# Wider exponentials in an attention loop, and split float32r down products in the feed-forward stage behind it

**Profile.** One profiled execution on the slowest core, in us unless ns is written; L12 is line 12 of the kernel. 1 busy time (PEld: TensorE's weight loads), 2 busy tenths in 40 slices (PEclk: granted clock), 3 DMA queues, 4 the chain that ended last, 5 costly groups with the idle time before them and its releaser, 6 DMA issues. The chain is left out here.

```text
span 1344.8 us, 20162 instructions
## 1 busy us (share of the span) xinstructions
PE 1283.9 (95%) x7964; PEld 522.6 (39%) x7964; DVE 474.3 (35%) x1309; ACT 1087.7 (81%) x1278; POOL 99.6 (7%) x110
## 2 busy tenths in 40 slices
PE   7779999999999999999999999999997889999997
PEld 4423223333333333333333333333332556666664
DVE  4402102222321322232132323213132677666665
ACT  5559999999999999999999999999996333333332
POOL 0000001000000100000010000001000111111111
PEclk9979999999999999999999999999998899999999
DMA  6515111310411131041123104113100223333330
GB/s 208 160 39 165 48 51 53 110 37 29 130 29 49 63 110 37 29 130 29 37 75 111 37 29 126 33 36 112 43 9 32 95 81 140 141 141 138 136 141 24
DMA packets 45313, 108.24 MB, mean 80 GB/s; under 512 B 7456, under 2 KB 26784, under 8 KB 42144
## 3 DMA queue, kind: packets, MB, share of 16 engines
q1 hardware_dynamic: 44064, 102.72, 23.5%
q10 hardware_dynamic: 1152, 4.19, 0.9%
HBM read 73.08 MB, written 33.82 MB: 79 GB/s over the span
## 5 line engine op out<-in xcount | busy, mean ns | idle before, releaser
L884 ACT ACTIVATE p_sb<-psum 128x1024 f32<-128x1024 f32 x1024 | 940.9, 1085 | 17.3 <-PE psum L794 17.3
L810 PE MATMUL psum<-p_sb,v_w 128*32 128x512 f32 x4096 | 547.4, 607 | 0.7 <-ACT p_sb L884 0.7
L794 PE MATMUL psum<-q_sb,k_sb 32*128 32x512 f32 x2048 | 373.4, 496 | 11.4 <-ACT p_sb L884 11.4
L794 PEld LDWEIGHTS psum<-q_sb,k_sb 32*128 32x128 f32 x2048 | 159.8, 182 | 390.9 <-ACT p_sb L884 352.1
L1100 ACT ACTIVATE act_h<-psum 128x512 f32<-128x512 f32 x128 | 76.5, 598 | 119.5 <-PE psum L1021 117.9
L914 DVE COPY o_sb<-psum 128x512 f32<-128x512 f32 x64 | 44.3, 691 | 363.7 <-PE psum L810 363.7
L1021 PE MATMUL psum<-xh,w_hi 128*128 128x512 f32 x192 | 136.1, 709 | 7.9 <-POOL xl L998 7.9
L1043 PE MATMUL psum<-act_h,e 128*128 128x512 f32 x256 | 133.2, 604 | 7.9 <-DVE act_h L1124 7.9
L810 PEld LDWEIGHTS psum<-p_sb,v_w 128*32 128x32 f32 x4096 | 80.7, 108 | 127.3 <-issue 123.2
L917 DVE RECIPROCAL r_sb<-psum 128x16 f32<-128x16 f32 x64 | 16.5, 257 | 223.1 <-PE psum L818 223.1
L635 POOL TENSOR_TENSOR rstd<-ve,neg_half 128x4 f32<-128x4 f32 x32 | 38.9, 1214 | 604.7 <-DVE ve L563 604.7
(11 more groups left out here) (101 smaller groups left out, 786.2 us busy)
## 6 DMA issues: line engine op xcount, KB each, us to landing
q_sb<-q_rows SPq DMA_DIRECT2D x32, 512.0 KB, 3.7
parts<-comb_rows SPq DMA_DIRECT2D x8, 2048.0 KB, 7.1
q_rows<-parts SPq DMA_DIRECT2D x24, 512.0 KB, 5.0
k_rows<-parts SPq DMA_DIRECT2D x24, 512.0 KB, 5.2
k_sb<-k_rows SPq DMA_DIRECT2D x128, 96.0 KB
q_sb<-comb_rows SPq DMA_DIRECT2D x8, 1024.0 KB, 4.5
k_sb<-comb_rows SPq DMA_DIRECT2D x8, 1024.0 KB, 6.7
x_sb<-in_xT ACTq DMA_DIRECT2D x8, 512.0 KB, 5.2
```

Of the source, the lines that this page charges most:

```text
L794: mm = pe.matmul(psum[:, 2 * slot(p) + hh], k_sb[rows, u, t * P:(t + 1) * P].bitcast(F32R), q_sb[rows, u, c * NC:(c + 1) * NC].bitcast(F32 ...
L810: mm = pe.matmul(psum[32 * j:32 * j + 32, 6 + o % 2], v_w[:, u, t, j, :], p_sb[:, s % EXP_SLOTS, j, :], start=(t == 0), stop=(t == NT - 1))
L884: act.activation(p_sb[:, s % EXP_SLOTS, 2 * pair:2 * pair + 2, :], psum[:, 2 * slot(p):2 * slot(p) + 2, :], ACT.Exp).then_inc(exps, 1)
```

**Starting point.**

| What | Value |
|---|---|
| Time, median of 3 runs | 1347.13 us |
| Profiled execution, its own time | 1346.46 us |
| Its span in the trace | 1344.8 us |
| TensorE busy | 1283.9 us (95%) |
| ScalarE busy | 1087.7 us (81%) |
| VectorE busy | 474.3 us (35%) |
| GpSimd busy | 99.6 us (7%) |
| Stretch 200 to 1000 us (attention) | TensorE 791.1, ScalarE 796.2, VectorE 211.4, GpSimd 41.4 us busy |
| Stretch 1100 to 1344 us (tail) | TensorE 236.9, VectorE 165.4, ScalarE 87.5, GpSimd 41.1 us busy |

**Task.**

```python
qkv = einsum('bnc,cd->bnd', x, w_qkv)                # -> q, k, v; q = q * 8**-0.5
attn = softmax(einsum('bhnd,bhmd->bhnm', q, k))
a = einsum('bhnm,bhmd->bhnd', attn, v)               # -> [b, n, 128]
x = layernorm(x + a @ w_proj + b_proj)
shared = silu(x @ sw1) * (x @ sw3) @ sw2             # hidden width 256
s = sigmoid(x @ router_w.T)                          # 8 experts, 2 best by s + router_bias
comb = one_hot(top2) * s_sel / sum(s_sel)
h = gelu(einsum('nd,edh->neh', x, ew1))              # hidden width 128 per expert
routed = einsum('ned,ne->nd', einsum('neh,ehd->ned', h, ew2), comb)
out = layernorm(x + shared + routed)
```

**Modification.** In the attention, the unit is no longer a pair of tiles but a triple: 2048 tiles go through 683 exponentials of 1536 columns over three PSUM banks (the last one of 1024), and two triples are in flight in place of three pairs. The ring p_sb has 15 tiles in place of 16. The projection and router products of a step are put together, and turns and fronts are put between two triples that are due in the same step.

In the tail, each float32 down product becomes three float32r products: w_hi h_hi, w_lo h_hi, w_hi h_lo. VectorE splits the down weights once, in the last attention batch. For each of the ten operands of a chunk ScalarE writes the high part (a copy to float32r), and the low part (a subtraction) is made by VectorE for three of them and by GpSimd for seven. The down products run seven steps behind the up products. Buffers move into memory freed by q and v, and the experts' weights of even chunks are broadcast there too.

```diff
-PAIRS_IN_FLIGHT = 3
-EXP_SLOTS = 4
+TRIPLE = 3
+P_RING = 5 * TRIPLE
...
-                def score_pair(it, p):
...
+                def score_triple(k):
+
+                    wait(pe, exps, k - 1)
+                    for i in units_of(k):
...
-                        mm = pe.matmul(psum[:, 2 * slot(p) + hh], k_sb[rows, u, t * P:(t + 1) * P].bitcast(F32R),
+                        mm = pe.matmul(psum[:, i % (2 * TRIPLE)], k_sb[rows, u, t * P:(t + 1) * P].bitcast(F32R),
                                        q_sb[rows, u, c * NC:(c + 1) * NC].bitcast(F32R),
                                        start=True, stop=True)
                     mm.then_inc(scores, 1)
...
-                            act.activation(p_sb[:, s % EXP_SLOTS, 2 * pair:2 * pair + 2, :],
-                                           psum[:, 2 * slot(p):2 * slot(p) + 2, :], ACT.Exp).then_inc(exps, 1)
...
+                    act.wait_ge(scores, k + 1)
+
+                    wait(act, pv, (units[-1] - P_RING) // GROUP + 1)
+                    at, bank = units[0] % P_RING, units[0] % (2 * TRIPLE)
+                    act.activation(p_sb[:, at:at + len(units), :], psum[:, bank:bank + len(units), :],
+                                   ACT.Exp).then_inc(exps, 1)
...
-            DOWNS = 1 + E
-            LAG = 6
+            DOWNS = SB + E
+            LAG = 7
+            BY_DVE = (1, 4, 7)
...
+                def h_lo(u, d):
+
+                    item = DOWNS * u + d
+                    pool.wait_ge(h_hi_out, item + 1)
+                    wait(pool, down, item + 1 - RING)
+                    pool.tensor_tensor(lo_ring[:, item % RING], operand(d), hi_ring[:, item % RING],
+                                       ALU.subtract).then_inc(h_lo_pool, 1)
...
                 for n in range(CHUNKS):
...
                     if n:
+                        for d in (8, 9):
+                            h_lo(n - 1, d)
+                    h_lo(n, 0)
+                    h_lo(n, 2)
+                    if n:
                         power(pool, n - 1, 1)
+                    for d in (3, 5):
+                        h_lo(n, d)
                     if n + 1 < CHUNKS:
                         split_lo(n + 1)
+                    h_lo(n, 6)
...
-                        pe.wait_ge(scaled, E * u + n)
-                        mm = pe.matmul(y, e2[:, n - 1], act_h[:, (n - 1) % 4], start=False, stop=(n == E))
-                    mm.then_inc(down, 1)
+                    pe.wait_ge(h_hi_out, item + 1)
+                    pe.matmul(y, whi, hi, start=(n == 0), stop=False)
+                    pe.matmul(y, wlo, hi, start=False, stop=False)
+                    pe.wait_ge(*lo_made(u, n))
+                    pe.matmul(y, whi, lo, start=False, stop=(n == DOWNS - 1)).then_inc(down, 1)
...
+                def h_hi(u, d):
+
+                    item = DOWNS * u + d
+                    act.wait_ge(*((gated_out, SB * u + d + 1) if d < SB else (scaled, E * u + d - SB + 1)))
+                    wait(act, down, item + 1 - RING)
+                    act.activation(hi_ring[:, item % RING], operand(d), ACT.Copy).then_inc(h_hi_out, 1)
...
-                        user = e - 4 if e >= 4 else e - 4 - 1
-                        wait(act, down, DOWNS * u + user + 2)
-                        act.activation(act_h[:, e % 4], psum[:, H_BANKS[(2 * SB + e) % 4]],
+                        if e >= 4 or u:
+                            act.wait_ge(*lo_made(u if e >= 4 else u - 1, SB + (e + 4) % E))
+                        act.activation(operand(SB + e), psum[:, H_BANKS[(2 * SB + e) % 4]],
                                        ACT.Gelu).then_inc(gelu_out, 1)
+                        h_hi(u, e)
```

More of the change, by code:

```diff
@@ L635, in power @@
             pool.tensor_tensor(rstd_2[:, which], ve_2[:, which], neg_half[:], ALU.pow).then_inc(std_out[which], 1)
-        wide = parts[:].bitcast(F32).rearrange("p a b n -> p (a b n)")
         narrow = [t[:].rearrange("p a n -> p (a n)") for t in (q_sb, k_sb)]
@@ L643, in comb_of @@
             if n % CH == 0:
-                return wide[:, e * NC:(e + 1) * NC]
+                return qk_all[:, e // 2, 0, e % 2 * NC:(e % 2 + 1) * NC]
             return narrow[e // HALF_E][:, e % HALF_E * NC:(e % HALF_E + 1) * NC]
@@ L652, in spread_comb @@
             if u == 0:
-                sp.dma_start(wide[:, 0:E * NC], row.partition_broadcast(P)).then_inc(comb_in[u], 16)
+                sp.dma_start(qk_all[:, 0:E // 2, 0, :],
+                             row.partition_broadcast(P).rearrange("p (a n) -> p a n", n=N)).then_inc(comb_in[u], 16)
             else:
@@ L657, in spread_comb @@
                                  row[i * HALF_E * NC:(i + 1) * HALF_E * NC].partition_broadcast(P)).then_inc(comb_in[u], 16)
+        late_parts = parts[:].rearrange("p a b n -> p (a b n)")
+        e2_hi, e2_lo = late_parts[:, 0:E * C], late_parts[:, E * C:2 * E * C]
+        s2_hi, s2_lo = (late_parts[:, (2 * E + i * SB) * C:(2 * E + (i + 1) * SB) * C] for i in range(2))
+        freed_q = qk_all[:, :, 0, :]
+        freed_v = v_w[:].rearrange("p u t j r -> p (u t j r)").rearrange("p (i n) -> p i n", n=NC)
+        RING = 6
         STATS_STEPS, GATES_STEPS, EXP_STEPS = 3, 11, 2
@@ L662, in seq_postln_moe_kernel @@
         with ExitStack() as ctx:
-            p_sb = sb("p_sb", [P, EXP_SLOTS, GROUP, NC], ctx=ctx)
+            p_sb = sb("p_sb", [P, P_RING, NC], ctx=ctx)
             o_sb = sb("o_sb", [P, 2, NC], ctx=ctx)
@@ L676, in seq_postln_moe_kernel @@
             block = ctx.enter_context(nc.Block())
-            PAIRS = 2 * STEPS
+            UNITS = ITS * STEPS * GROUP
+            TRIPLES = -(-UNITS // TRIPLE)
             OCH = 2 * CH
@@ L681, in seq_postln_moe_kernel, with units_of, triples_for @@
             x_flat = x_t[:].rearrange("p a t c -> p (a t c)")
[L683 to L690, removed]
+            def units_of(k):
+                return range(TRIPLE * k, min(TRIPLE * (k + 1), UNITS))
+            def triples_for(units):
+                return -(-units // TRIPLE)
             def front_of(b, w):
@@ L707, in body @@
                         for u in range(2):
-                            wait(sp, scores, count(it, PAIRS, (u + 1) * PAIRS // 2 - PAIRS))
+                            wait(sp, scores, triples_for(GROUP * (it * STEPS + (u + 1) * STEPS // 2 - STEPS)))
                             if h == 0 and u == 0 and not first:
@@ L778, in _ @@
                 pe.wait_ge(v_zero, 2)
-                def score_pair(it, p):
[L782 to L792, removed]
+                def score_triple(k):
+                    wait(pe, exps, k - 1)
+                    for i in units_of(k):
+                        s, j = divmod(i, GROUP)
+                        it, s = divmod(s, STEPS)
+                        (u, c), t = divmod(s // NT, CH), s % NT
+                        if j == 0 and c == 0 and t == 0:
+                            pe.wait_ge(q_in[u], 16 * (it + 1))
+                            pe.wait_ge(k_in[u], K_LOADS * (it + 1))
                         rows = slice(ROWS * j, ROWS * (j + 1))
-                        mm = pe.matmul(psum[:, 2 * slot(p) + hh], k_sb[rows, u, t * P:(t + 1) * P].bitcast(F32R),
+                        mm = pe.matmul(psum[:, i % (2 * TRIPLE)], k_sb[rows, u, t * P:(t + 1) * P].bitcast(F32R),
                                        q_sb[rows, u, c * NC:(c + 1) * NC].bitcast(F32R),
@@ L807, in weigh @@
                         wait(pe, o_norm, count(it, OCH, o - 1))
-                    pe.wait_ge(exps, count(it, PAIRS, 2 * s + 2))
+                    first_unit = GROUP * (it * STEPS + s)
+                    pe.wait_ge(exps, triples_for(first_unit + GROUP))
                     for j in range(GROUP):
                         mm = pe.matmul(psum[32 * j:32 * j + 32, 6 + o % 2], v_w[:, u, t, j, :],
-                                       p_sb[:, s % EXP_SLOTS, j, :], start=(t == 0), stop=(t == NT - 1))
+                                       p_sb[:, (first_unit + j) % P_RING, :], start=(t == 0), stop=(t == NT - 1))
                     mm.then_inc(pv, 1)
@@ L825, in bank_taken, with front @@
                     pe.wait_ge((a_out, u_ready, x1T_out, sig_out)[stage], n + 1)
-                def front(b, w, off):
+                def front(b, w):
                     n, c, stage, bank = front_of(b, w)
-                    if off == 3:
-                        pe.wait_ge(o_norm, count(b, 2 * OCH, w))
-                    if stage == 0 and off == 4:
+                    pe.wait_ge(o_norm, count(b, 2 * OCH, w))
+                    if stage == 0:
                         turn_attn(pe, n, bank)
[L834 to L838, removed]
+                    if stage == 1:
+                        pe.wait_ge(weights_in, 16 * WEIGHTS)
+                        project(pe, n, bank, range(CT))
+                    if stage == 2:
@@ L839, in front, with triples_before @@
                         turn_x1(pe, n, bank)
[L840 to L844, removed]
```

(107 more changed lines are left out.)

2 lines of the change are left out of this document (removed).

**Outcome.** Slower: a run takes 3.6% more time than it did.

The changed kernel takes 1395.93 us (median of four runs, 1394.97 to 1397.95); in the same session the kernel before took 1347.58 us. The ratio is 1.036, with a 95% interval of 1.0342 to 1.0378: 48 us slower, where 30 us faster was forecast.

A forecast was written before the change was run, and what follows sets the result against it. The prediction took ScalarE to bound the attention and TensorE the tail, with VectorE and GpSimd becoming the tail's limit after the change. 1347 - 23 (attention) - 7 (tail) = 1317 us, between 1295 and 1340 us.

The forecast's parts named there:

- 23 us from the attention: Attention, bound by ScalarE: 683 exponentials of 1341 ns make 916 us, 25 us less than 940.9 us; 23 us taken.
- 7 us from the tail: Tail: most of a 27 us gain from shorter down products expected lost to VectorE and GpSimd; 7 us taken.
- the 27 us that the shorter matmuls were to be worth: Tail, TensorE: ten down products per chunk 0.17 us shorter each, 1.7 us of 17.4 us, over 16 chunks.
- the collision between VectorE and GpSimd: Tail: a scaling overlapping GpSimd's subtraction took 1.15 us instead of 0.69; half of eight overlaps per chunk cost 0.46 us or more.
- the 16 to 18 us: Tail: time VectorE and GpSimd need per chunk if overlaps and GpSimd's waits add up, making them the limit.
- the 14.1 us that it was given: Tail, GpSimd's work per 15.7 us chunk: eight operations of 1.59 us and a power step of 1.4 us.
- waits of GpSimd in its fixed order add some: Tail: GpSimd's waits in its fixed order of operations lengthen a chunk somewhat; no separate size given.
- The slow side: Tail: every GpSimd operation delays VectorE, then TensorE through ScalarE's copies; 19.5 us chunk, 34 us added, 1358 us; slower: 0.09.

**Why the prediction was wrong.**

The forecast was 1317 us, 30 us faster: 23 us from the attention and 7 us from the tail. The kernel took 1395.93 us. The cause first. The 48 us are -24.7 us from the attention (the exponentials) and +72.5 us from the tail (the split down products), and the tail's loss comes from the seven subtractions per chunk that were given to GpSimd. With these seven narrowed to 64 of 512 columns and all else of the change kept, the kernel took 1318.12 us in place of 1395.93 us; with all low parts on VectorE it took 1345.37 us.

**The attention was right.** The prediction took 1341 ns for an exponential of 1536 columns and a gain of 23 us. Measured were 1348 ns, and 24.7 us with the exponentials alone (1323.45 beside 1348.14 us). The fixed cost that vanishes is real: 512 columns more cost 1348 - 919 = 429 ns, while a 1024-column exponential took 919 ns back to back, so each instruction carries some 60 ns beside its columns (919 - 2 x 429). TensorE kept ahead with two triples in flight; ScalarE's idle time before its exponentials was 17.5 us, and 17.3 us before the change. The Trainium skill, in "ScalarE: Activation LUTs", section "What ACT_TABLE_LOAD costs", gives 0.833 ns per column and an overlap of about 93 ns for activations back to back; the trace agrees with the first within 1%, 429 / 512 = 0.838 ns.

**The matmuls in the tail were sized right, but they no longer set the pace.** A down product became 0.70 us in place of 0.86 us, so a chunk needs 15.7 us of matmuls. The chunk took 21.52 us all the same, because the chain of waits left TensorE: it stood still 2.79 us for a low part and 1.89 us for the input's split in one chunk. Even with GpSimd's subtractions narrowed a chunk took 17.05 us, and only 5.3 us of the 27 us that the shorter matmuls were to be worth came through (1318.12 beside 1323.45 us).

**The step that failed is the one from the collision between VectorE and GpSimd to the length of a chunk.** The prediction saw the collision, a VectorE product of 1.15 us in place of 0.69 us beside a GpSimd subtraction. It reckoned that half of eight such overlaps would cost 0.46 us or more each, added this to the engines' work, and took the 16 to 18 us that came out as the chunk. The collisions cost more than that, and above all the chunk is not the busiest engine's work:

- The collision is not a slowdown by 0.46 us but a stop for nearly all that is left of the other's instruction. In the trace after, a product that started 1.23 us before the end of GpSimd's subtraction lasted 1.79 us, ending 0.56 us behind it. The 0.46 us was one phase of it, read from a tail with one GpSimd subtraction per chunk: there 0.60 us of the subtraction were left, and the product ended 0.55 us behind it.
- The products' mean went from about 0.74 to 1.22 us, over all eight of a chunk, which is 3.8 us per chunk where the prediction had put 1.8 us, and GpSimd's subtractions took 1.49 us in place of 1.28 us undisturbed. With the products' second operand read from PSUM in 14 of the 16 chunks they took 682 ns and the kernel 1365.35 us: at least 30.6 us of the 72.5 us are this stop. It is at least that, as VectorE's three low parts still collided there, now at 1373 ns in place of 680 ns.
- Each stop lies in a ring of dependences: product, high part on ScalarE, low part, down product, and gelu, which waits for a low part before it reuses a buffer. Of ScalarE's 81.2 us idle time before its gelus in the steady tail, 58.0 us were ended by GpSimd's low parts. So neither engine was full: in each chunk of 21.52 us VectorE was busy 17.2 us, stops included, and GpSimd 13.0 us. VectorE's 17.2 us lie inside the 16 to 18 us of the forecast, and GpSimd's 13.0 us below the 14.1 us that it was given (reckoned from the 1.59 us of a subtraction that was itself stretched). What busy time could not show is the 4.3 us by which a chunk is longer than VectorE's work in it.

The Trainium skill names this collision, in "SBUF — State Buffer", section "Who interferes with whom": a VectorE instruction with two SBUF inputs contends with a GpSimd instruction that reads SBUF, and one with at most one SBUF input, outside the 2-port modes, does not. The traces agree on both: with two SBUF inputs the product took 1219 to 1245 ns on average, with one from SBUF and one from PSUM 682 ns.

**GpSimd's order was named and underrated.** The prediction let "waits of GpSimd in its fixed order add some". The power step stood in the middle of the subtractions and waited 2.3 us for VectorE's statistics with a high part lying ready. With the power step moved to the end of the chunk, the kernel took 1380.66 us, 15.3 us less. That is a fifth of the loss; the products were still held up (1219 to 1493 ns on average). Order and stop are not separate costs: the statistics stood behind a stopped product on VectorE, and with the products' second operand in PSUM and the order as it was, GpSimd's wait for them fell from 2.32 to 0.79 us per chunk.

**The slow side named the mechanism, 38 us too short, and was given 0.09.** The prediction's strongest way to a slower kernel was that every GpSimd operation holds VectorE up and the delay reaches TensorE through ScalarE's copies, with a chunk of 19.5 us and 1358 us; the chunk took 21.52 us and the kernel 1395.93 us. The trace before held only one such overlap per chunk, and seven more subtractions were added.

**TensorE's clock added to it.** The granted clock was 0.95 over the steady tail, and 1.00 there with GpSimd's subtractions narrowed or gone. In the changed kernel, behind standstills of 2.79 and 1.89 us, a float32r matmul took 0.43 us in place of 0.23 us for some 3 us, which is the lower of the two levels, 1.2 in place of 2.4 GHz. Chunks with such a stretch in their chain took 22.52 to 23.02 us and those at a clock of 1.00 20.94 to 20.97 us, with the same standstills, so the clock cost 6.8 us over twelve chunks; by the same rate that is an estimated 9 us of the 72.5 us. Two further chunks at 0.92 were no longer: there the slow matmuls ran while TensorE was about to wait for the input's split anyway.

What stays open is how the other 42 us (72.5 - 30.6) divide between the collisions of VectorE's three low parts, GpSimd's 1.28 us for a subtraction that VectorE does in 0.68 us, its order and that clock, and why the clock fell in some chunks and not in others with the same standstills.

**What to carry to other kernels.**

Before work is moved to an idle GpSimd, look at what VectorE reads while it will run: operations with two SBUF operands and GpSimd's subtractions took turns here, so their times added up instead of overlapping, and one collision seen in a trace is a sample of a stop whose length depends on phase. Then follow the chain of waits through one chunk: the sum of an engine's work is only a lower bound for its length. Here the same subtractions cost 50.6 us less on the busier VectorE, and even so 21.9 us more than unsplit down products. A larger instruction on the engine that bounds a stage is worth the fixed cost of the instructions it removes, which two widths in the trace give beforehand.

**What the runs showed of the hardware.**

- An exponential from PSUM costs 1348 ns back to back for 1536 columns and 919 ns for 1024; one alone of 1024 columns lasted 1.02 us. The third bank's 512 columns added 429 ns, about as much as the second bank's (422 ns, from 598 to 1020 ns).
- VectorE's 128x512 float32 product of two SBUF operands took 0.68 us undisturbed and up to 1.79 us beside a GpSimd subtraction; with one PSUM operand it averaged 682 ns beside as many subtractions.
- GpSimd's 128x512 subtraction took 1.28 us undisturbed and up to 1.77 us. At 128x64 it still took 448 ns, and the power of a 128x4 tile took 1.39 us beside VectorE's products of two SBUF operands and 1.01 us beside those with one from PSUM.
